# Opening loads in order of use, expert rows ahead of attention output, and 47 expert tiles in a two-layer transformer kernel

## Chip, cores and metric

One core of one Trainium2 chip. The metric is device time in microseconds (us) of one execution, the median of several runs. Engines: PE multiplies matrices (PEld is its weight load), DVE, ACT and POOL work on tiles, SP issues most DMAs on one queue (SPq).

## What is computed

Two layers over x of 8 sequences x 256 tokens x 256 numbers, all in float32. Layer 0 runs attention (16 heads of 16 with one shared key and value head, causal) and a SwiGLU of 704 hidden units with integer weight codes side by side on the same normalised input. Layer 1 runs attention with block-scaled codes (16 heads of 128) beside a mixture of 16 experts of 176 hidden units, two per token, plus a shared expert:

```python
xn = _layernorm(x)
x = x + _L0_attn_ref(xn, ...) + _L0_ffn_ref(xn, ...)
xn = _layernorm(x)
x = x + _L1_attn_ref(xn, ...) + _L1_ffn_ref(xn, ...)
```

## The kernel before, in words

Precision is kept by splitting float32 operands into a high part (an ACT copy to fp32r) and a low part (a DVE subtraction) and multiplying high x high, high x low and low x high. Every weight therefore has a raw load, a high copy and a low subtraction.

**Opening (`stage_layer0`, lines 143 to 279).** A block of its own holds the staging tiles, which lie where hidden and probability tiles come later. SP loads the block scales of layer 1 first (L206), then all weights of layer 0 and of the shared expert (L208), then the first x (L211). After that it writes the scaled block scales back to memory (L214) and refills one integer tile, `raw_int`, for `w_up` (L216) and for the shared weights (L219), each time when DVE has read it. POOL issues 17 loads of columns (L226), builds the constants and clears `k3`, `v_wide` and `q3` (L241). DVE multiplies the block scales (L261), converts `w_gate` and `w_up` (L264, L266), and, when ACT has made the high parts (L255), makes the low parts (L278). All engines meet at the end of the block; only then does the main program begin.

**Layer 0.** Four turns of 512 tokens; a turn has 24 units of attention. For the first turn a list `front` comes ahead of the units: x statistics (L668 to L673), the reciprocal root on POOL (L507), `xn` (L681), transposes (L945), queries (L847), keys and values (L957), and eight of twelve hidden products (L965). Queries are stored to scratch memory by SP (L437) and loaded back spread over heads (L445). SP works strictly in order: two chunks of layer 1's weight codes and scales (L412, L413), the next x (L430), query stores, query loads, then per unit a clear of the expert row buffer (L420), a store of finished weights (L424) and a load of the next chunk. POOL multiplies codes by scales (`split`, L514 to L518) and makes hidden low parts (L522). A unit is scores (L897, L899), a row maximum on DVE (L792), exponentials on ACT (L553), transposes (L907), high and low copies (L561, L796) and the product with values (L923 to L925).

**Second stage (`stage_second`).** 64 head steps (g) of layer 1's attention, all through `product3` (L1647). During steps 3 to 11 the tokens are routed; POOL then scatters token rows into tiles of 128 rows, one expert per tile, with 32 indirect DMAs (L1300). From step 16 on each head step has six numbered slots, and four slots in a row cycle through X (transpose rows, L1692), D (down product), H (transpose hidden, L1704) and U (up product) of successive tiles; a pair of steps takes 12 slots, three tiles. `after_slot` on ACT and DVE empties a slot's bank: for X, ACT makes `xTe` high (L1361) and DVE `xTe` low (L1453). In an even step slot 4 is an X: PE transposes the rows right behind the product with values, ACT and DVE first empty the attention output `oT` (L1420, L1446) and then the rows, and PE, after the next value projection, waits in `released` for the low rows before slot 5.

`SLOT_TILES` is rounded up to 48; the row buffer is cleared in 16 DMAs of three tiles.

Of the kernel before, what the change touches and what calls it, by code (L numbers as in the profile page):

```python
# [38 lines left out]
REP = P // HD0  # L39
TILES = TOKENS // P  # L40
# [13 lines left out]
def stage_layer0(nc, ctx, dram):  # L54
# [3 lines left out]
    DUP_H, DUP_S = 5 * P - HT[5], 2 * P - ST[2]  # L58
# [22 lines left out]
    qT = [q_both[:, i] for i in range(2)]  # L81
    xn1T = [sb(f"xn1T{i}", [P, DC, PAIR], R32) for i in range(2)]
    gated_s = sb("gated_s", [P, 2, PAIR])
    x1 = sb("x1", [P, TP, D])
# [23 lines left out]
    hT = [sb(f"hT{i}", [P, len(HT), PAIR], R32) for i in range(2)]  # L108
    pT = [sb(f"pT{i}", [P, 2, 512], R32) for i in range(2)]
    region_end = nc.sbuf_base  # L110
# [6 lines left out]
    bq = sb("bq", [P, DC])  # L117
    bk = sb("bk", [48, 1])
    bv = sb("bv", [P, 2, HD0])
    s_gate = sb("s_gate", [P, len(HT)])  # L120
    s_up = sb("s_up", [P, len(HT)])
# [18 lines left out]
    x_got = sem("x_got")  # L140

    nc.sbuf_base = region_stage
    with ExitStack() as staging:
        def stage(name, shape, dt=F32):
            return staging.enter_context(nc.sbuf_tensor(name, shape, dt))

        def stage_sem(name):
            return staging.enter_context(nc.semaphore(name))

        mask_f = stage("mask_f", [P, P])  # L150
        ones_f = stage("ones_f", [1, P])
        raw_qkv = stage("raw_qkv", [P, DC, QW])
        raw_o = stage("raw_o", [P, DC, D])
        raw_ob = stage("raw_ob", [1, D])
        raw_int = stage("raw_int", [P, DC, HID], I32)
        raw_down = stage("raw_down", [P, len(HT), D], I32)
        raw_s13 = raw_int[:].bitcast(F32)
        raw_s2 = stage("raw_s2", [P, len(ST), D])
        raw_gw = stage("raw_gw", [P, DC, EXPERTS])
        block_scales = stage("block_scales", [4 * FEAT // D, FEAT])  # L160
        scales_in = stage_sem("scales_in")
        scaled = stage_sem("scaled")
        scales_out = stage_sem("scales_out")
        raw_in = stage_sem("raw_in")
        gate_zero = stage_sem("gate_zero")
        columns_in = stage_sem("columns_in")
        const_ok = stage_sem("const_ok")
        pads_zero = stage_sem("pads_zero")
        prep_act = stage_sem("prep_act")
        prep_dve = stage_sem("prep_dve")  # L170
        block = staging.enter_context(nc.Block())

        loads = [
            (raw_qkv[:, :, 0:D], dram["WqkvT"][:, 0:D].rearrange("(c p) n -> p c n", p=P)),
            *[(raw_qkv[:, c, D:D + P].rearrange("p (r n) -> p r n", r=REP),
               dram["WqkvT"][c * P:(c + 1) * P, D:D + HD0].unsqueeze(1).to_broadcast([P, REP, HD0])) for c in range(DC)],
            (raw_qkv[:, :, D + P:], dram["WqkvT"][:, D + HD0:].rearrange("(c p) n -> p c n", p=P)),
            (raw_o[:], dram["out_wT"].rearrange("(c p) n -> p c n", p=P)),
            (raw_ob[:], dram["out_b"].rearrange("(a n) -> a n", a=1)),
            *[(bv[:, i, :], dram["Wqkv_b"][D + HD0:].rearrange("(a n) -> a n", a=1).partition_broadcast(P)) for i in range(2)],  # L180
            (s_down[:], dram["s_down"].rearrange("(a n) -> a n", a=1).partition_broadcast(P)),
            (raw_down[:, 0:5, :], dram["wdownT"][0:5 * P, :].rearrange("(m p) n -> p m n", p=P)),
            (raw_down[DUP_H:, 5, :], dram["wdownT"][5 * P:, :]),
            (raw_s2[:, 0:2, :], dram["sw2T"][0:2 * P, :].rearrange("(m p) n -> p m n", p=P)),
            (raw_s2[DUP_S:, 2, :], dram["sw2T"][2 * P:, :]),
            (raw_gw[:], dram["gate_wT"].rearrange("(c p) n -> p c n", p=P)),
            (raw_int[:], dram["wgateT"].rearrange("(c p) n -> p c n", p=P)),
        ]
        FIRST = 16 * len(loads)
        column_loads = [  # L190
            *[(bq[:, c:c + 1], dram["Wqkv_b"][c * P:(c + 1) * P].rearrange("(p a) -> p a", a=1)) for c in range(DC)],
            *[(bk[HD0 * i:HD0 * (i + 1), :], dram["Wqkv_b"][D:D + HD0].rearrange("(p a) -> p a", a=1)) for i in range(3)],
            *[(t[:, m:m + 1], dram[n][at:at + P].rearrange("(p a) -> p a", a=1))
              for t, n in ((s_gate, "s_gate"), (s_up, "s_up")) for m, at in enumerate(HT)],
        ]


        splits = [(raw_qkv[:, :, 0:D + P], w_qkv[0][:], w_qkv[1][:]), (raw_o[:], w_o[0][:], w_o[1][:]), (raw_ob[:], ob[0][:], ob[1][:]),
                  (raw_s2[:], w_s2[0][:], w_s2[1][:]),
                  (raw_gw[:], *[w_gate1[:, :, i * EXPERTS:(i + 1) * EXPERTS] for i in range(2)]),  # L200
                  (raw_qkv[:, :, D + P:], w_v[:, :, 0, :], w_v[:, :, 1, :]),
                  (raw_s13, w_s13[0][:], w_s13[1][:])]

        @block.sync
        def _(sp):
            sp.dma_start(block_scales[:], dram["w_scales"].rearrange("m a b n -> (m a b) n")).then_inc(scales_in, 16)  # L206
            for dst, src in loads:
                sp.dma_start(dst, src).then_inc(raw_in, 16)  # L208
            for half in range(2):
                a = half * TP // 2  # L210
                sp.dma_start(x_in[:, 0, a:a + TP // 2, :], dram["x"][a * P:(a + TP // 2) * P, :].rearrange("(t p) n -> p t n", p=P))\  # L211
                    .then_inc(x_got, 16)
            sp.wait_ge(scaled, 1)
            sp.dma_start(dram["scales"].rearrange("m a b n -> (m a b) n"), block_scales[:]).then_inc(scales_out, 16)  # L214
            sp.wait_ge(prep_dve, 1)
            sp.dma_start(raw_int[:], dram["wupT"].rearrange("(c p) n -> p c n", p=P)).then_inc(raw_in, 16)  # L216
            sp.wait_ge(prep_dve, 2)
            for i, n in enumerate(("sw1T", "sw3T")):
                sp.dma_start(raw_s13[:, :, SHARED * i:SHARED * (i + 1)],  # L219
                             dram[n].rearrange("(c p) n -> p c n", p=P)).then_inc(raw_in, 16)  # L220
            sp.wait_ge(scales_out, 16)

        @block.gpsimd
        def _(pool):
            for dst, src in column_loads:
                pool.dma_start(dst, src).then_inc(columns_in, 16)  # L226
            pool.memset(ident[:], 0.0).then_inc(const_ok, 1)
            pool.memset(mask_f[:], 0.0).then_inc(const_ok, 1)
# [11 lines left out]
            for padded in (k3, v_wide, q3):  # L240
                pool.memset(padded[:].bitcast(F32), 0.0).then_inc(pads_zero, 1)  # L241
# [1670 lines left out]
```

## Time and profile before

| | us |
|---|---|
| median of 3 runs (1234.35 to 1236.71) | 1235.36 |
| the profiled execution's own time | 1233.31 |
| its span in the trace | 1231.5 |

Of the span PE is busy 88%, DVE 68%, ACT 56%, POOL 40%. The profile divides the span into 40 slices; PE is idle in the first, and slices 19 and 20 show it at the lower clock. In most of the rest it is above 80%. A row of the trace gives the start, the duration, the engine, the line, what is written and read, and in brackets how long the engine had been idle and what released it.

### The profile page before, as it was taken

How to read it: one execution, taken by the hardware profiler on the slowest of the kernel's cores; microseconds unless marked ns; L12 is line 12 of the kernel's file. 1: busy time of each engine (PE TensorE's matmuls, PEld its weight loads, DVE VectorE, ACT ScalarE, POOL GpSimd, SP SyncE). 2: the span in 40 equal slices, each digit the busy share in tenths (PEclk: the TensorE clock that was granted, in tenths of full speed). 3: DMA queues.
4: the chain of work that ended last, by engine and by line, in shares of the span. 5: the costliest groups of instructions: out<-in, count | busy, mean ns of one | idle time of the engine just before them, and what ended most of it. 6: DMA issues, size and time to landing. Idle time of an engine off the chain costs nothing.

```text
span 1231.5 us, 21567 instructions
## 1 busy us (share of the span) xinstructions
PE 1088.1 (88%) x7522; PEld 995.3 (81%) x7522; DVE 834.4 (68%) x1613; ACT 685.9 (56%) x1918; POOL 495.5 (40%) x566
## 2 busy tenths in 40 slices
PE   0678899899888888999299999999999999999997
PEld 0477888878877767888199999999899999989996
DVE  3567578787666564887167766777777776767775
ACT  1276576567466433555156666666666666555553
POOL 6346365355366000004814434434343434388400
PEclk9989899999889999999599999999999999999999
DMA  6555763763855355653234445444444453333230
GB/s 167 106 141 173 154 199 115 175 198 121 174 158 170 113 156 149 199 180 103 85 100 125 129 125 184 131 137 135 124 149 136 155 149 114 94 104 104 69 104 18
DMA packets 148556, 166.87 MB, mean 136 GB/s; under 512 B 14081, under 2 KB 114722, under 8 KB 148386
## 3 DMA queue, kind: packets, MB, share of 16 engines
q1 hardware_dynamic: 144834, 157.10, 44.2%
q0 software_dynamic: 3616, 8.40, 2.1%
q8 instruction: 61, 1.00, 0.3%
q14 instruction: 45, 0.37, 0.1%
HBM read 116.70 MB, written 48.76 MB: 134 GB/s over the span
## 4 chain that ended last, share of the span: by engine, by line
PE 57%; DVE 18%; ACT 8%; DMA 4%; issue 4%; another core or an unknown queue 3%; SPq 2%; POOL 1%; DVEq 0%; POOLq 0%; ACTq 0%
PE ps_m L1647 22%; PE ps_s L1647 9%; PE ps_t L1647 4%; PE ps_b L1647 4%; DMA scales<-d_scales 3%; DVE probs_a L1623 3%; PE ps_c L1647 2%; PE ps_t L1763 2%; ACT probs L553 2%; PE ps_c L1763 2%; PE ps_b L847 2%; ACT probs_a L1412 2%; DVE neg_max_a L1615 2%; PE ps_t L907 1%
## 5 line engine op out<-in xcount | busy, mean ns | idle before, releaser
L1647 PE MATMUL ps_m<-xTa,w_qk 128*128 128x512 f32 x768 | 203.5, 404 | 21.0 <-issue 9.1
L1412 ACT ACTIVATE probs_a<-ps_s,neg_max_a 128x256 f32<-128x256 f32 x256 | 117.8, 472 | 174.1 <-DVE neg_max_a L1615 170.5
L1647 PEld LDWEIGHTS ps_m<-xTa,w_qk 128*128 128x128 f32 x768 | 139.2, 191 | 54.2 <-issue 15.8
L1615 DVE TENSOR_REDUCE neg_max_a<-ps_s 128x2 f32<-128x512 f32 x128 | 88.2, 691 | 80.3 <-PE ps_s L1647 49.7
L553 ACT ACTIVATE probs<-ps_s,neg_max 128x128 f32<-128x128 f32 (+1 forms) x256 | 104.6, 420 | 57.6 <-DVE neg_max L792 56.5
L1313 POOL CAST we_down<-raw_down_e 88x512 fp32r<-88x512 f32 x48 | 29.2, 608 | 230.4 <-DMA raw_down_e<-in_we_down 230.4
L1647 PE MATMUL ps_m<-w_v,xTa 128*128 128x256 f32 x768 | 108.2, 289 | 6.6 <-issue 6.5
L1647 PE MATMUL ps_t<-pTa,v 128*128 128x256 f32 x768 | 104.1, 284 | 1.4 <-issue 1.4
L1647 PE MATMUL ps_s<-kTa,qTa 128*128 128x256 f32 x768 | 103.0, 284 | 1.4 <-DVE kTa L1446 1.3
L561 ACT ACTIVATE pT<-ps_t 128x512 fp32r<-128x512 f32 x96 | 57.6, 600 | 81.1 <-PE ps_t L907 80.4
L1647 PEld LDWEIGHTS ps_m<-w_v,xTa 128*128 128x128 f32 x768 | 97.5, 192 | 5.9 <-issue 5.8
L1647 PEld LDWEIGHTS ps_t<-pTa,v 128*128 128x128 f32 x768 | 97.1, 191 | 2.0 <-issue 1.9
L1647 PEld LDWEIGHTS ps_s<-kTa,qTa 128*128 128x128 f32 x768 | 96.7, 191 | 2.2 <-DVE kTa L1446 2.0
L1309 POOL TENSOR_TENSOR we_up<-raw_up,we_up 128x704 fp32r<-128x704 f32 x48 | 81.8, 1704 | 33.0 <-ACT we_up L1355 32.8
L1623 DVE TENSOR_TENSOR probs_a<-probs_a,ps_s 128x512 f32<-128x512 f32 x128 | 88.0, 687 | 4.4
L514 POOL TENSOR_TENSOR parts<-codes,scales 128x256 fp32r<-128x256 f32 x64 | 47.8, 747 | 94.1 <-DMA scales<-d_scales 94.1
L1446 DVE SCALAR_TENSOR_TENSOR qTa<-ps_m,columns,qTa 128x512 fp32r<-128x512 f32 x64 | 47.9, 748 | 49.9 <-ACT qTa L1387 49.4
L796 DVE TENSOR_TENSOR pT<-ps_t,pT 128x512 fp32r<-128x512 f32 x96 | 65.6, 684 | 15.8 <-ACT pT L561 15.5
L1446 DVE SCALAR_TENSOR_TENSOR kTa<-ps_m,columns,kTa 128x512 fp32r<-128x512 f32 x64 | 48.0, 750 | 41.2 <-ACT kTa L1392 41.2
L792 DVE TENSOR_REDUCE neg_max<-ps_s 128x2 f32<-128x512 f32 (+1 forms) x96 | 65.3, 681 | 13.5 <-PE ps_s L899 13.5
L907 PE MATMUL ps_t<-ident,probs 128*128 128x128 f32 x384 | 61.8, 285 | 12.0 <-DVE pT L796 11.6
L1300 POOL DMA_INDIRECT d_xs<-rows_s,slot x32 | 31.8, 993 | 99.1 <-DVE slot L1510 89.6
(245 smaller groups left out, 2808.6 us busy)
## 6 DMA issues: line engine op xcount, KB each, us to landing
w_qk<-d_w_head SPq DMA_DIRECT2D x64, 512.0 KB
raw_up<-in_we_up SPq DMA_DIRECT2D x48, 352.0 KB, 3.6
d_w_head<-parts SPq DMA_DIRECT2D x128, 128.0 KB, 2.2
raw_down_e<-in_we_down SPq DMA_DIRECT2D x48, 176.0 KB
codes<-in_w_codes SPq DMA_DIRECT2D x64, 128.0 KB
scales<-d_scales SPq DMA_DIRECT2D x64, 128.0 KB
q<-d_q_scr SPq DMA_DIRECT2D x24, 256.0 KB, 6.6
d_xs<-zeros SPq DMA_DIRECT2D x16, 384.0 KB, 5.1
```

Source lines behind the costliest of these rows:

```text
L553: last = act.activation(probs[:, g % 3, a * w:(a + 1) * w], ps_s[g % 2][:, a * w:(a + 1) * w], ACT.Exp, bias=neg_max[:, g % 2, a:a + 1], s ...
L561: act.activation(pT[0][:, g % 2, :], ps_t[:], ACT.Copy).then_inc(t_high.sem, 1)
L792: dve.tensor_reduce(neg_max[:, g % 2, 0:nh], ps_s[g % 2][:].rearrange("p (h k) -> p h k", h=nh), AX.X, ALU.max, negate=True).then_inc(max_ ...
L796: dve.tensor_tensor(pT[1][:, g % 2, :], ps_t[:], pT[0][:, g % 2, :].bitcast(F32), ALU.subtract)\
L907: last = pe.transpose(ps_t[:, b * P:(b + 1) * P], probs[:, g % 3, b * P:(b + 1) * P], ident[:])
L1309: pool.tensor_tensor(we_up[1][:, b, :], raw_up[:, b, :], we_up[0][:, b, :].bitcast(F32), ALU.subtract).then_inc(up_ok, 1)
L1412: last = act.activation(probs[:, s, t, :], ps_s[s][:, t * SEQ:(t + 1) * SEQ], ACT.Exp, bias=neg_max[:, s, t:t + 1], scale=1.0, accum_out=s ...
L1446: dve.scalar_tensor_tensor(out=dst, in0=src, scalar=bias, in1=high.bitcast(F32), op0=ALU.add, op1=ALU.subtract).then_inc(signal, 1)
L1615: dve.tensor_reduce(neg_max[:, s, :], ps_s[s][:].rearrange("p (t k) -> p t k", t=2), AX.X, ALU.max, negate=True).then_inc(max_ok, 1)
L1623: dve.tensor_tensor(probs[:, s], probs[:, s], ps_s[s][:, 0:2].unsqueeze(2).to_broadcast([P, 2, SEQ]), ALU.mult)\
L1647: last = pe.matmul(out, lhs[i], rhs[j], start=start and n == 0, stop=stop and n == 2, skip_group_check=True)
L1763: last = pe.transpose(ps_t[s][:, (2 * k + t) * P:(2 * k + t + 1) * P], probs[:, s, t, k * P:(k + 1) * P], ident[:])
```

## The change

It replaces the opening block by instructions of the main program, swaps two steps of the expert work and drops one expert tile.

SP's order at the start is now: x (two halves), `w_qkv`, one tile `small` with all columns, `w_gate`, `w_up`, block scales, then the late weights (`w_down`, `w_o`, `out_b`, `w_s2`, `w_gw`, `w_s13`, `s_down`), each as one contiguous DMA from an input that the host laid out. Then SP waits until DVE has scaled the block scales, writes them, waits until they have landed, loads two chunks, and goes on with the query stores and loads; the load of the second x comes after them. The late weights are split at the end of units 1 to 7, one part a unit. `q3` is cleared by ACT (heads 0 to 7), DVE (8 to 11) and POOL (12 to 15). POOL's two first `split` calls come behind the hidden low parts of `front`.

```diff
 def sync(sp):
+        for half, landed in enumerate((x_half, x_got)):
+            a = half * TP // 2
+            sp.dma_start(x_in[:, 0, a:a + TP // 2, :], ...).then_inc(landed, 16)
+        for dst, name, landed in ((raw_qkv, "w_qkv", qkv_in), (small, "small", qkv_in), (raw_gate, "w_gate", gate_up_in),
+                                  (raw_up, "w_up", gate_up_in)):
+            sp.dma_start(dst[:], dram[name]).then_inc(landed, 16)
+        sp.dma_start(block_scales[:], dram["w_scales"].rearrange("m a b n -> (m a b) n")).then_inc(scales_in, 16)
+        late_loads = [(raw_down, "w_down"), (raw_o, "w_o"), (raw_ob, "out_b"), (raw_s2, "w_s2"), (raw_gw, "w_gw"), (raw_s13, "w_s13")]
+        for dst, name in late_loads:
+            sp.dma_start(dst[:], dram[name]).then_inc(late_in, 16)
+        sp.dma_start(s_down[:], ...).then_inc(late_in, 16)
         for i in range(2):
             sp.sem_inc(w_out[i].sem, 32)
-        sp.wait_ge(zero_ok, 1)
+        sp.wait_ge(scaled, 1)
+        sp.dma_start(dram["scales"].rearrange("m a b n -> (m a b) n"), block_scales[:]).then_inc(scales_out, 16)
+        sp.wait_ge(scales_out, 16)
         for n in range(2):
             load_chunk(n)
-        load_x(1)
         for c in range(DC):
             store_q(0, c)
         load_q(0, 0)
         load_q(0, 1)
+        load_x(1)
+        sp.wait_ge(zero_ok, 1)
...
 def gpsimd(pool):
+        for padded in (k3[:], v_wide[:], q3[:, Q_ZERO[1]:, :]):
+            pool.memset(padded.bitcast(F32), 0.0).then_inc(pads_zero, 1)
...
         inverse_root(0, TP)
+        lows(front)
         for n in range(2):
             split(n)
-        lows(front)
...
 def scalar(act):
+        act.activation(q3[:, 0:Q_ZERO[0], :]..., zeros[:]..., ACT.Copy)
+        act.wait_ge(qkv_in, 32)
+        for raw, (high, _), scale in qkv_parts:
+            act.activation(high, raw, ACT.Copy, scale=scale).then_inc(qkv_high, 1)
...
+            if LATE_AT <= g < LATE_AT + len(late_parts):
+                raw, (high, _) = late_parts[g - LATE_AT]
...
+                act.activation(high, raw, ACT.Copy).then_inc(late_high, 1)
...
 def vector(dve):
+        dve.memset(q3[:, Q_ZERO[0]:Q_ZERO[1], :].bitcast(F32), 0.0)
...
+        dve.tensor_scalar(var_eps[:, 0:TP], mv[:, 0:TP, 1], EPS, None, ALU.add).then_inc(var_ok, 1)
+        dve.wait_ge(scales_in, 16)
+        dve.tensor_scalar(block_scales[0:D // BLOCK, :], block_scales[0:D // BLOCK, :], HD1 ** -0.5, None, ALU.mult).then_inc(scaled, 1)
         normalise(0, tiles_of(x_in[:, 0]), tiles_of(xn), ln_done)
+        for n, (raw, (high, low), scale) in enumerate(qkv_parts):
+            dve.wait_ge(qkv_high, n + 1)
+            dve.scalar_tensor_tensor(out=low, in0=raw, scalar=scale, in1=high.bitcast(F32), op0=ALU.mult, op1=ALU.subtract)\
+                .then_inc(qkv_ready, 1)
...
         for item in front:
+            if item[0] == "q" and item[2] == 0:
+                dve.wait_ge(gate_up_in, 32)
+                for raw, w in ((raw_gate, w_gate), (raw_up, w_up)):
+                    dve.tensor_scalar(w[:], raw[:], ZERO_POINT, None, ALU.subtract).then_inc(gate_up_ready, 1)
             early_item(item)
...
+            if g == 0:
+                dve.wait_ge(late_in, 16 * LATE_LOADS)
+                dve.tensor_scalar(w_down[:], raw_down[:], ZERO_POINT, None, ALU.subtract).then_inc(down_ready, 1)
+            if LATE_AT < g <= LATE_AT + len(late_parts):
...
+                dve.tensor_tensor(low, raw, high.bitcast(F32), ALU.subtract).then_inc(late_ready, 1)
...
-SLOT_TILES = -(-(TOP_K * TOKENS + EXPERTS * (P - 1)) // P)
-SLOT_TILES += SLOT_TILES % 2
-SLOTS = SLOT_TILES * P
+SLOT_TILES = (TOP_K * TOKENS + EXPERTS * (P - 1)) // P
+CLEARED = -(-SLOT_TILES // (4 * TURNS))
+SLOTS = CLEARED * 4 * TURNS * P
...
 # on ACT, and in the same form on DVE
+            if E and not odd:
+                after_slot(slot(g, 4))
             if back:
                 act.wait_ge(o_full, g)
                 act.activation(oT[0][:], ps_t[0][:], ACT.Identity, bias=...).then_inc(o_high, 1)
-            if E:
-                after_slot(slot(g, 5 if odd else 4))
+            if E and odd:
+                after_slot(slot(g, 5))
```

## Rows read from the trace of the kernel before

**Rows 1.** Busy time by stretch: stretch, its length, each engine's busy time, clock, DMA

```profile
0.00:34.60 34.60, 0.00 (x0) 0.00 (x0) 12.46 (x15) 6.00 (x11) 20.36 (x33) 1.00 0.56 149
60.50:100.00 39.50, 31.44 (x209) 28.38 (x210) 26.04 (x50) 29.77 (x112) 20.56 (x26) 0.91 0.59 141
584.00:615.00 31.00, 9.10 (x30) 5.87 (x28) 4.29 (x9) 3.75 (x12) 25.19 (x29) 0.59 0.26 92
660.00:1054.00 394.00, 385.83 (x2812) 364.81 (x2811) 278.48 (x552) 254.28 (x652) 162.22 (x136) 1.00 0.45 139
```

**Rows 2.** Timeline of the opening, 0 to 40 us: start, duration, engine, line

```profile
4.15 1.22 DVE L261 TENSOR_SCALAR block_scales<-block_scales 8x2048 f32<-8x2048 f32 x1 [4.15 <-DMA block_scales<-in_w_scales]
...
14.62 6.91 POOL L241 MEMSET q<- 128x8192 f32 x1
17.94 4.34 DVE L264 TENSOR_SCALAR w_gate<-raw_int 128x1408 fp32r<-128x1408 int32 x1 [12.58 <-DMA raw_int<-in_wgateT]
...
26.42 0.89 DVE L266 TENSOR_SCALAR w_up<-raw_int 128x1408 fp32r<-128x1408 int32 x1 [4.13 <-DMA raw_int<-in_wupT]
...
34.99 1.41 DVE L668 BATCH_NORM_STATS2 stats<-x_in 128x6 f32<-128x256 f32 x4 [0.69 <-PEq L143]
...
38.19 1.38 DVE L681 TENSOR_SCALAR xn<-x_in,mv,rstd 128x256 f32<-128x256 f32 x4 [1.18 <-POOL rstd L507]
```

**Rows 3.** Timeline of the first products and the query path, 37 to 75 us

```profile
42.36 5.91 PE L847 MATMUL ps_m<-xnT,w_qkv 128*128 128x512 f32 x18 [1.41 <-DVE xnT L689]
...
46.05 0.75 DVE L691 SCALAR_TENSOR_TENSOR sT<-ps_m,bq,sT 128x512 fp32r<-128x512 f32 x1 [3.74 <-ACT sT L568]
...
51.28 2.79 SPq L445 DMA_DIRECT2D q<-d_q_scr  x6
...
60.84 0.56 PE L899 MATMUL ps_s<-k,q 128*128 128x128 f32 x4
...
62.40 1.28 DVE L792 TENSOR_REDUCE neg_max<-ps_s 128x4 f32<-128x512 f32 x2
```

**Rows 4.** DMA from 0 to 40 us: GB/s in 40 slices of 1 us

```profile
GB/s 0 82 210 226 136 74 213 15 43 224 305 284 252 230 253 295 376 354 117 8 0 0 0 54 321 346 0 0 124 352 245 0 0 0 0 10 143 116 74 230
```

**Rows 5.** DMA from 46 to 62 us: GB/s in 40 slices of 0.4 us, and the query loads

```profile
GB/s 0 0 0 0 215 340 343 346 67 13 312 361 338 287 0 59 210 284 110 100 110 136 136 118 110 100 110 128 136 108 105 110 105 105 100 102 105 105 102 123
...
q<-d_q_scr SPq DMA_DIRECT2D x6, 256.0 KB, 9.3
```

**Rows 6.** Busy time of L255 (ACT), then of L278 (DVE), behind the splits of w_qkv

```profile
28.60:34.60 6.00, 3.16 (x6) 1.00 0.33 113
...
29.74:34.60 4.86, 3.62 (x6) 1.00 0.19 69
```

**Rows 7.** Groups by line, 27.5 to 34.6 us: the conversion of w_down on DVE

```profile
L272 DVE TENSOR_SCALAR w_down<-raw_down 128x1536 fp32r<-128x1536 int32 x1 | 1.0, 951 | 0.0
```

**Rows 8.** Who waited for whom, 655 to 1080 us: total, times, longest

```profile
PE ps_c L1647 <- DVE xTe L1453: 8.1, 15, 0.5
```

**Rows 9.** Timeline of an even head step with expert slots, 791 to 818 us

```profile
809.46 0.37 ACT L1361 ACTIVATE xTe<-ps_c 128x256 fp32r<-128x256 f32 x1
809.65 0.34 DVE L1459 SCALAR_TENSOR_TENSOR h_fe<-ps_m,gated_e 128x176 f32<-128x176 f32 x1
809.90 0.74 DVE L1446 SCALAR_TENSOR_TENSOR oT<-ps_t,columns,oT 128x512 fp32r<-128x512 f32 x1
...
811.03 0.95 PE L1647 MATMUL ps_c<-we_down,hTe 88*128 88x256 f32 x6 [0.54 <-DVE xTe L1453]
```

**Rows 10.** Chain that ended last, 786 to 840 us: one tile's pieces

```profile
796.21 0.22 PE ps_m L1704 x2
...
797.87 0.96 PE ps_c L1647 x6
...
800.21 0.22 PE ps_s L1692 x2
...
801.81 0.69 PE ps_s L1647 x6
```

More of the change, by code:

```diff
@@ L39 @@
 REP = P // HD0
+SMALL = DC + 1 + 2 * len(HT) + 2 * HD0
 TILES = TOKENS // P
@@ L116, in stage_layer0 @@
     w_v = sb("w_v_l0", [P, DC, 2, HD0], R32)
[L117 to L121, printed above, removed]
+    small = sb("small", [P, SMALL])
+    bq, bk = small[:, 0:DC], small[0:48, DC:DC + 1]
+    s_gate, s_up = (small[:, DC + 1 + i * len(HT):DC + 1 + (i + 1) * len(HT)] for i in range(2))
+    bv = small[:, SMALL - 2 * HD0:].rearrange("p (i d) -> p i d", i=2)
     half_gate = sb("half_gate", [P, len(HT)])
@@ L1627, in _ @@
                 flush(l0_step, g, 4 if odd else 3)
+            if E and not odd:
+                after_slot(slot(g, 4))
             if back:
@@ L1630, in _ @@
                 low(oT[1][:], ps_t[0][:], oT[0][:], columns[:, 2, (g - 1) % H:(g - 1) % H + 1], o_done)
-            if E:
-                after_slot(slot(g, 5 if odd else 4))
+            if E and odd:
+                after_slot(slot(g, 5))
             flush(l0_step, g, 5 if odd else 4)
@@ L1879, with tiled @@
     g = lambda name: _np.asarray(inputs[name])
+    wqkv, bqkv = g("L0_attn_Wqkv_w").T, g("L0_attn_Wqkv_b")
+    chunked = lambda w: w.reshape(DC, P, -1).transpose(1, 0, 2)
+    def tiled(w, at, padding):
+        tiles = _np.stack([w[a:a + P] for a in at], 1)
+        tiles[0:at[-2] + P - at[-1], -1] = padding
+        return tiles
     halves = lambda w, rows: w.reshape(DC, HEADS1 // 2, rows, D).transpose(0, 2, 1, 3).reshape(DC, rows, FEAT)
@@ L1883 @@
         "x": g("L0_attn_x").reshape(TOKENS, D),
[L1884 to L1888 removed]
+        "w_qkv": chunked(_np.concatenate([wqkv[:, 0:D], _np.tile(wqkv[:, D:D + HD0], (1, REP)), wqkv[:, D + HD0:]], 1)),
+        "small": _np.concatenate([bqkv[0:D].reshape(DC, P).T, _np.tile(bqkv[D:D + HD0], REP).reshape(P, 1),
+                                  *[_np.stack([g(f"L0_ffn_s_{n}")[at:at + P] for at in HT], 1) for n in ("gate", "up")],
+                                  _np.tile(bqkv[D + HD0:], (P, 2))], 1),
+        "w_o": chunked(g("L0_attn_out_w").T), "out_b": g("L0_attn_out_b").reshape(1, D),
+        "w_gate": chunked(g("L0_ffn_wq_gate").T), "w_up": chunked(g("L0_ffn_wq_up").T),
+        "w_down": tiled(g("L0_ffn_wq_down").T, HT, int(ZERO_POINT)), "s_down": g("L0_ffn_s_down"),
         "w_codes": _np.stack([g(f"L1_attn_w{m}_codes").reshape(DC, P, FEAT) for m in "qkv"] +
```

250 lines of the change are left out of this document (104 added, 146 removed).

## Prediction, made before the changed kernel ran

> **What bounds the kernel now.** I read the busy time by stretch first, then the timeline of the opening, then who waited for whom in the expert steps, then the chain that ended last. The stretches show where time lies that PE does not use. In the first 34.6 us PE does nothing at all: DVE works 12.46 us, ACT 6.00, POOL 20.36 [rows 1]. From 660 to 1054 us, the stretch of the experts, PE is busy 385.83 of 394 us [rows 1], so only fewer products or fewer of the short waits can help there. Between 584 and 615 us PE works 9.10 of 31 us while POOL sends the token rows out [rows 1]; the change does not touch the code there. The units of layer 0 are mixed: from 60.5 to 100 us PE is busy 31.44, ACT 29.77 and DVE 26.04 of 39.5 us [rows 1].
>
> **The opening: what is removed.** Before, the first `xn` starts at 38.19 us, because it lies behind the end of a block that holds all weights [rows 2]. Afterwards x is loaded first, but in DVE's order the wait for the block scales stands between the statistics and `xn`. So that load sets the start, and I cost it. Ahead of it on SP's queue lie x (512 KB), `w_qkv` (400), `small` (24), `w_gate` and `w_up` (704 each); with its own 256 KB that is 2600 KB, 2.66 MB. What rate? In the long stretch of loads from 9 to 18 us the slices show 224 to 376 GB/s, mean 286; the lone `w_up` and the last loads, which have long rows, reach 346 and 352 [rows 4]. The new loads are whole tiles with rows of 1 KB to 8 KB, nearer to these; I take 320. First bytes move in the slice from 1 us [rows 4]; say 1.75 us, since its 82 GB/s is a quarter of a slice at that rate. 1.75 + 2.66/0.32 = 10.05, plus 0.4 to the signal (`w_up`: last bytes in the slice ending at 26, DVE starts at 26.42 [rows 2, 4]) is 10.45. Scaling takes 1.22 us [rows 2], so `xn` starts at 11.7.
>
> What is hidden below that: x itself (0.52 MB at that rate) lands before 5 us, its statistics take 2.0 us (34.99 to 38.19 less the wait of 1.18 for POOL's root), the root those 1.18 [rows 2]. The clears: `q3` cost POOL 6.91 us for 16 heads [rows 2]; its quarter is 1.7, ACT has half and is idle until `w_qkv` lands, DVE a quarter ahead of x. Beside POOL's clear the `w_gate` conversion took 4.34 us, the same shape alone 0.89 [rows 2]: a DVE instruction may stand until POOL's fills end. Even then (the fills, 1.7 for `q3` and less for the rest, end near 6 us, and DVE's own clear follows) statistics and root end near 11 us, just under the scaling. If the scales came early, this would be late next.
>
> Behind `xn` DVE has three low parts of `w_qkv` and `w_v` (800 columns; at the query's 0.75 us for 512 [rows 3], 1.2 us) and three tiny ones ahead of the low parts of `xnT`; those wait for PE and ACT in that time anyway, so of some 1.7 us I charge 0.5. The two conversions of 0.89 us stand ahead of the first query's low part, but the first query takes PE and ACT 3.7 us (42.36 to 46.05 [rows 3]), which covers them. So the products that began at 42.36 begin at 42.36 - (38.19 - 11.7) + 0.5 = 16.4: **26.0 us gained**.
>
> **SP's order.** Everything on the query path stands behind the new wait for the scales to be written. SP issues that write at 11.7. Ahead in its queue are the late loads, 2257 KB or 2.31 MB: 10.05 + 7.2 = 17.25, then 0.26 MB and a landing of 1 to 2 us: about 19.3. The four chunk issues take 1.9 us (six query loads took 2.79 [rows 3]), so SP reaches the query store at 21.2; the first query is ready at 46.80 - 26.0 = 20.8. Before, the loads of the queries ran from 51.28 at about 105 GB/s [rows 3, 5], 768 KB for the first sequence, hence until about 60; the scores came at 60.84, but the row maximum on DVE only at 62.40, when the last hidden tile was done [rows 3]. So 0.6 us of lateness finds cover: 0. The second x comes behind the query loads and is wanted eleven units later: 0. The first two `split` calls move behind three hidden low parts; the stores that wait for them come some 10 us later against the units, behind query loads (1.57 MB at 105 GB/s) that fill the queue until about 67 anyway [rows 5]: 0, up to 2.
>
> **The late weights.** What was done in the opening now stands in units 0 to 7: ACT 3.16 us, DVE 3.62 + 0.95 [rows 6, 7]. Bounds: nothing, if it all falls into waits, and 7.7, if each lies on the path. ACT is busy 75% of that stretch [rows 1]; I charge ACT's 3.16 at that share, 2.4, and DVE's nothing, as its copies follow ACT's by a unit: **+2.4**.
>
> **Expert rows.** In each even step PE waits 0.54 us for the low rows; 15 such waits are 8.1 us, and a sixteenth has another name [rows 8]. In the timeline ACT has `xTe` at 809.46, DVE ends `h_fe` at 809.99, then does `oT` until 810.64 and only then the rows, and PE starts at 811.03, 0.4 us on [rows 9]. With rows first, DVE needs 809.99 + 0.4 = 810.4, and PE's value projection ends at 811.03 - 0.54 = 810.49. The wait goes but for some hundredths: 16 x 0.51 = **-8.2**. `oT` ends 0.4 us later; PE wants it only in the next step, behind a down product and two projections. Next late would be PE itself.
>
> **47 tiles.** One X, D, H and U fewer on a full PE: 0.22 + 0.96 + 0.22 + 0.69 [rows 10] = **-2.1**. The buffer's clears stay 16 of three tiles.
>
> **Sum.** -26.0 + 2.4 - 8.2 - 2.1 = -33.9 on the profiled execution's 1233.31 gives 1199.4. The median of the runs shown is 2.05 us higher, so against it 1201.5. About 0.2%, 2.5 us, is what can be told from no change.
>
> **Rivals.** *Slow loads.* At the 210 GB/s that the slices from 1 to 18 us average [rows 4], the scales land at 14.8, `xn` starts at 16.0, the written scales land at 27.8, and SP reaches the query store at 29.7, not 25.1: a gain of 21.7 less 4.0 (0.6 is covered), so 1233.31 - 17.7 + 2.4 - 10.3 = 1207.7, on the median 1210. For it: the old opening ran so. Against: it had thousands of tiny rows. At the other end, with scales that land about 3.3 us after their issue, at 7 us, as when they went first (4.15 [rows 2]), the root decides: some 28.5 gained, 1199.
>
> *The row order gives nothing*, because something else that `released` or the down product waits for is late next: 1209.7. For it: a wait for several things shows only the last. Against: the wait and the end of DVE's low rows fit to 0.05 us [rows 9].
>
> *The stall at 584 us moves.* PE issues slowly there with nothing shown that it waits for; were this its instruction stream being late behind the scattered rows, a program shifted by a few instructions could lose 10 us more or less of the 31 [rows 1]: 1191 or 1211. The Trainium skill (Runtime: NRT & Kernel Launch, Instruction fetch mechanics) calls crossing a block of instructions mostly hidden; by that rule the stall would not shift, and the sum stays as it is. The 9.10 us of work in 31 are at least not hidden time.
>
> *Slower.* SP's wait for the written scales is the one place that could cost more than all gains. 5.23 MB must pass before it ends. The gains elsewhere are 7.9 us; the scores come late enough to eat them when SP reaches the query store at 46.8 + 7.9 + 0.6 = 55.3, that is, at about 104 GB/s. Just that rate stands in the rows for loads into few partitions [rows 5]; beyond it the kernel is slower, at 95 GB/s by 5 us: 1240. Against: loads into all partitions never ran so slowly for long [rows 4].
>
> **Chances.** Forecast 0.68 (its own range 1196 to 1207), slow loads 0.12, no gain from the order 0.08, stall moved 0.08, slower 0.03, no change 0.01. Leaving out a tenth on either side, the range is 1193 to 1213. Faster 0.96, same 0.01, slower 0.03.
>
> **What would show it.** Right: the scaling of the block scales starting at 10 to 11 us, `xn` at about 11.7, the first query product near 16.4, the first row maximum near 36.5; no wait of PE for `xTe` among the long ones; 47 loads of expert weights. Wrong: DVE idle for the scales beyond 13 us, SP at the query store after the query is done by more than a microsecond, ACT's copies pushing unit after unit, or a new wait of PE for `oT`.

## The result, and the profile after

The changed kernel takes 1201.1 us (median of 8 runs, 1197.6 to 1205.55); the kernel before, on the same chip, 1235.26 (8 runs). The ratio is 0.9721, 95% interval 0.9693 to 0.975: faster by 34 us, where 1201.5 was forecast. The profiled execution took 1198.99 us, with a span of 1197.3. A second set of runs of the same kernel on another chip (e11 below) gives 0.9723 (0.9699 to 0.9747). One run of e5 that took 1350.35 us at a granted clock of 0.75, where its others have 0.96 to 0.97, is left out of its ratio. The granted clock of PE differs between executions in several places, as the last section shows, and shifts the later stages by several us; so small effects are read from stages of a profile, not from totals alone.

The timeline of the opening of the changed kernel answers to [rows 2] and [rows 3]:

```profile
3.69 1.44 DVE L728 BATCH_NORM_STATS2 stats<-x_in 128x6 f32<-128x256 f32 x4 [0.25 <-DMA x_in<-in_x]
...
3.76 1.80 POOL L419 MEMSET q<- 128x2048 f32 x1
...
12.50 1.22 DVE L735 TENSOR_SCALAR block_scales<-block_scales 8x2048 f32<-8x2048 f32 x1 [6.66 <-DMA block_scales<-in_w_scales]
...
17.84 5.04 PE L820 MATMUL ps_m<-xnT,w_qkv 128*128 128x512 f32 x18 [1.46 <-issue]
...
18.61 0.33 SPq L306 DMA_DIRECT2D codes<-in_w_codes  x1
...
22.37 2.45 SPq L331 DMA_DIRECT2D d_q_scr<-sT  x4
27.06 2.79 SPq L339 DMA_DIRECT2D q<-d_q_scr  x6
```

VectorE idles 6.66 us for the block scales, which land at 12.47 where 10.45 was forecast; the first query product starts at 17.84 (16.4 forecast, 42.36 before). The chain of waits from 8 to 45 us shows what then sets the first scores:

```profile
3.76 8.71 DMA block_scales<-in_w_scales
...
12.50 1.22 DVE block_scales L735
...
23.70 3.34 DMA d_q_scr<-sT
...
27.94 8.41 DMA q<-d_q_scr
...
37.50 0.70 DVE neg_max L757
```

It runs through the store of the queries and their loading back: 8.41 us for the 768 KB of the first half. The first row maximum starts at 37.50 (36.5 forecast, 62.40 before).

In the expert steps, the timeline of an even step answers to [rows 9]:

```profile
786.34 0.39 ACT L1349 ACTIVATE xTe<-ps_c 128x256 fp32r<-128x256 f32 x1 [0.45 <-PE ps_c L1684]
...
786.89 0.34 DVE L1449 SCALAR_TENSOR_TENSOR h_fe<-ps_m,gated_e 128x176 f32<-128x176 f32 x1
787.15 0.41 DVE L1443 TENSOR_TENSOR xTe<-ps_c,xTe 128x256 fp32r<-128x256 f32 x1
...
787.48 0.74 DVE L1436 SCALAR_TENSOR_TENSOR oT<-ps_t,columns,oT 128x512 fp32r<-128x512 f32 x1
...
787.62 0.97 PE L1639 MATMUL ps_c<-we_down,hTe 88*128 88x256 f32 x6
```

The low rows now come ahead of `oT`, and the down product has no idle time noted before it. The list of who waited for whom, 625 to 1050 us, has lost the entry of [rows 8]; all that is left of PE's waits is

```profile
PE ps_s L1639 <- POOL we_up L1297: 1.5, 2, 0.8
PE ps_m L1639 <- DVE probs_a L1613: 0.4, 1, 0.4
PE ps_m L1639 <- DVE hTe L1453: 0.3, 1, 0.3
```

The first of these is new: twice, PE comes to a tile before GpSimd has its weights.

To follow where the time came from, take the start of each layer-0 unit's row maximum, and of ScalarE's copy of the query rows in each of the 64 head steps of layer 1, in the profile of before, less the same in another kernel. Each column but the first is such a gain in us; a term that costs nothing later stays in all columns to its right.

| kernel | ratio (95%) | unit 0 | unit 8 | unit 12 | unit 48 | unit 95 | step 16 | step 47 | step 63 |
|---|---|---|---|---|---|---|---|---|---|
| changed | 0.9721 (0.9693-0.975) | 24.9 | 22.2 | 22.1 | 21.4 | 19.6 | 19.7 | 28.6 | 32.8 |
| e11, the same | 0.9723 (0.9699-0.9747) | 23.9 | 21.0 | 19.4 | 19.4 | 21.6 | 16.8 | 25.9 | 29.9 |
| e1 | 0.9815 (0.9781-0.9849) | 23.4 | 19.9 | 19.8 | 19.7 | 19.3 | 14.2 | 13.8 | 18.1 |
| e2 | 0.9779 (0.9745-0.9812) | 23.1 | 20.7 | 18.2 | 16.5 | 13.2 | 10.9 | 20.4 | 21.3 |
| e3 | 0.9732 (0.9698-0.9766) | 22.8 | 20.4 | 20.4 | 16.0 | 17.0 | 14.7 | 24.5 | 28.5 |
| e4 | 0.9711 (0.9678-0.9744) | 23.7 | 20.6 | 19.0 | 21.3 | 18.6 | 16.1 | 25.6 | 29.8 |
| e5 | 0.9722 (0.9694-0.975) | 24.7 | 21.1 | 18.6 | 18.1 | 20.0 | 17.7 | 27.3 | 31.1 |
| e6 | 0.9726 (0.9701-0.9751) | 29.8 | 24.9 | 24.3 | 16.8 | 14.7 | 15.0 | 24.4 | 28.9 |
| e7 | 0.9717 (0.9692-0.9741) | 23.4 | 20.3 | 19.0 | 18.6 | 16.7 | 16.8 | 25.8 | 29.5 |
| e8 | 0.9732 (0.9707-0.9758) | 24.4 | 24.3 | 23.4 | 19.8 | 17.7 | 16.9 | 26.6 | 30.9 |
| e9 | 0.9676 (0.9648-0.9705) | 29.7 | 27.8 | 26.0 | 23.0 | 23.0 | 18.0 | 27.2 | 31.5 |
| e10 | 0.9712 (0.9687-0.9737) | 23.7 | 20.8 | 19.2 | 18.0 | 16.2 | 13.7 | 23.8 | 28.1 |

### The profile page after: what moved, and what is told of

It is laid out like the page before. It is cut to its first block, busy times and chain, and to the rows that moved or that the text cites. A ratio compares the mean times of both kernels' runs of the same rounds, so it can differ in the third digit from the quotient of the medians.

```text
span 1197.3 us, 21474 instructions
## 1 busy us (share of the span) xinstructions
PE 1085.0 (91%) x7506; PEld 993.0 (83%) x7506; DVE 832.1 (70%) x1611; ACT 688.6 (58%) x1916; POOL 480.3 (40%) x544
## 4 chain that ended last, share of the span: by engine, by line
PE 63%; DVE 15%; ACT 7%; DMA 5%; issue 4%; another core or an unknown queue 3%; SPq 2%; POOL 1%; DVEq 0%; ACTq 0%; POOLq 0%
PE ps_m L1639 25%; PE ps_s L1639 10%; PE ps_t L1639 6%; PE ps_b L1639 4%; ACT probs L472 2%; PE ps_t L1755 2%; PE ps_b L820 2%; PE ps_c L1639 2%; PE ps_c L1755 2%; DVE neg_max L757 2%; DMA scales<-d_scales 2%; PE ps_t L884 2%; DVE pT L761 1%; PE ps_m L967 1%
## 5 line engine op out<-in xcount | busy, mean ns | idle before, releaser
L1639 PE MATMUL ps_m<-xTa,w_qk 128*128 128x512 f32 x768 | 202.8, 402 | 20.5 <-DVE v L1458 10.9
L433 POOL TENSOR_TENSOR parts<-codes,scales 128x256 fp32r<-128x256 f32 x64 | 50.7, 792 | 82.3 <-DMA scales<-d_scales 82.1
```

The source lines that it names most:

```text
L433: pool.tensor_tensor(parts[0][:, b, :], codes[:, b, :], scales[:, b, :], ALU.mult).then_inc(w_own, 1)
L1639: last = pe.matmul(out, lhs[i], rhs[j], start=start and n == 0, stop=stop and n == 2, skip_group_check=True)
```

## Experiments

All are edits of the changed kernel. e1 to e4, e5 to e8 and e9 to e11 ran together, each group with its own runs of the kernel before.

**e1: the attention output first again.**

```diff
-            if E and not odd:
-                after_slot(slot(g, 4))
             if back:
...
-            if E and odd:
-                after_slot(slot(g, 5))
+            if E:
+                after_slot(slot(g, 5 if odd else 4))
```

> The changed kernel with attention output again emptied ahead of the expert rows in even steps. Theory (the row order is worth PE's wait for the low rows, 16 times): the wait of 0.5 us for xTe comes back 16 times, the pair of head steps goes from 25.2 back to 25.8 us, and the time is 8 to 10 us above the changed kernel's 1201 (1209 to 1211). Rival (the pairs became shorter because the weights or the other work moved): no more than 2 us above it.

Measured: ratio 0.9815. The gain stays flat over the expert steps, 14.2 at step 16 and 13.8 at step 47, where the changed kernel goes from 19.7 to 28.6 and e11 from 16.8 to 25.9. The list of waits, 625 to 1050 us, has the old entry back:

```profile
PE ps_c L1635 <- DVE xTe L1441: 8.2, 15, 0.5
```

So the row order is worth 9.2 to 9.5 us net (8.8 or 9.1, and the 0.4 that e1 loses), all of it in that stage. The ratios differ by 0.0094, some 12 us, with intervals of some 4 us to either side of each; the 2 to 3 us beyond the stage are within them. In the two profiles e1 is behind at step 16 already, in code that the edit doesn't touch.

**e2: 48 tiles.**

```diff
-SLOT_TILES = (TOP_K * TOKENS + EXPERTS * (P - 1)) // P
+SLOT_TILES = 48
```

> The changed kernel with 48 expert tiles. Theory (a tile costs its products alone): 2.1 us above the changed kernel, and the head steps from 48 on differ only by those. Rival (the tail gained more, because the shorter expert work also moved the gathers against PE's steps 47 to 51, where the changed kernel gained 4.25 us): about 4 us above it.

Measured: ratio 0.9779. From step 47 to step 63 this kernel gains 0.9, the changed kernel 4.2 and e11 4.05; the tile is thus worth 3.1 to 3.3 us, not the 2.1 of its four pieces. Near the end PE waits longer again for the scaled probabilities, 2.4 us in one wait where the changed kernel has 0.4; why one tile's absence shortens that wait was not tried. The ratios differ by 0.0058, some 7 us, again with intervals of some 4 us to either side; in this profile the rest lies ahead of step 16, in code that is the same.

**e3: the scaling of the block scales behind the products.** The wait and the scaling move from ahead of `normalise` to just ahead of the conversions in VectorE's order.

```diff
-        dve.wait_ge(scales_in, 16)
-        dve.tensor_scalar(block_scales[0:D // BLOCK, :], block_scales[0:D // BLOCK, :], HD1 ** -0.5, None, ALU.mult).then_inc(scaled, 1)
         normalise(0, tiles_of(x_in[:, 0]), tiles_of(xn), ln_done)
...
             if item[0] == "q" and item[2] == 0:
+                dve.wait_ge(scales_in, 16)
+                dve.tensor_scalar(block_scales[0:D // BLOCK, :], block_scales[0:D // BLOCK, :], HD1 ** -0.5, None, ALU.mult).then_inc(scaled, 1)
                 dve.wait_ge(gate_up_in, 32)
```

> The changed kernel with DVE's scaling of the block scales moved from ahead of xn to ahead of the two weight conversions. Rival (xn alone sets the start, and it waits for the scales): xn starts at about 7.1 instead of 13.6 us, and the first row maximum comes 6.5 us earlier. Theory (behind xn SP's order is late next: it writes the scales, waits, and loads two chunks before it stores a query): SP reaches the query store at about 20.7 us whatever PE has done, the first row maximum gains 1 to 2 us, and the time 1 to 2 us.

Measured: `xn` at 7.01 and the first query product at 11.23, over 6 us earlier than in the changed kernel, but SyncE, still behind the written scales, issues the query stores at 21.65 and the loads at 28.55; PE waits 9.3 us for the queries, and the first row maximum is at 39.61. An `xn` that is earlier by itself buys nothing.

**e4: the block scales loaded right behind x, the late weights issued behind the write of the scales.** Two blocks of SyncE's list change places.

```diff
+        sp.dma_start(block_scales[:], dram["w_scales"].rearrange("m a b n -> (m a b) n")).then_inc(scales_in, 16)
...
-        sp.dma_start(block_scales[:], dram["w_scales"].rearrange("m a b n -> (m a b) n")).then_inc(scales_in, 16)
...
-        for dst, name in late_loads:
-            sp.dma_start(dst[:], dram[name]).then_inc(late_in, 16)
...
         sp.wait_ge(scaled, 1)
...
+        for dst, name in late_loads:
+            sp.dma_start(dst[:], dram[name]).then_inc(late_in, 16)
```

> The changed kernel with the block scales loaded right behind x and the late weights issued behind the write of the scales. Theory (the load of the scales sets xn, their write sets the query store): both come about 6 us earlier, xn at about 7.3 us as the root then decides, the first row maximum 4.5 to 6 us earlier, the time 4 to 6 us below the changed kernel. Rival (the queue is full either way, and what goes first only delays the weights): the first row maximum gains less than 2 us, because w_qkv or the hidden weights come late in turn.

Measured: scaling at 6.66, `xn` at 7.96, first query product at 12.18, and the query stores issued at 16.71, 5.7 us ahead of the changed kernel. But SyncE's queue in the timeline reads

```profile
16.71 4.20 SPq L331 DMA_DIRECT2D d_q_scr<-sT  x4
27.51 2.79 SPq L339 DMA_DIRECT2D q<-d_q_scr  x6
```

10.8 us pass between the two lines (4.7 in the changed kernel), since the loads wait until the stores have landed, and these now come behind 2.3 MB of late weights and the loads of the two chunks. In e9 below, with the chunks still ahead of the stores but the late weights behind them, the same stretch takes 5.8 us. The first row maximum is at 38.69. The Trainium skill (DMA: Bandwidth & Descriptors, Queues, rings and completion order) says that each DMA engine takes the descriptors of a ring in order; these lines agree in so far as what is issued ahead holds up the stores, wanted or not.

**e5: chunk loads behind the queries.**

```diff
-        sp.wait_ge(scales_out, 16)
-        for n in range(2):
-            load_chunk(n)
         for c in range(DC):
             store_q(0, c)
         load_q(0, 0)
         load_q(0, 1)
+        sp.wait_ge(scales_out, 16)
+        for n in range(2):
+            load_chunk(n)
```

> Undoes one part: SP issues the loads of the first two weight chunks (and its wait for the written scales) behind the stores and loads of the queries instead of ahead of them. In the changed kernel the chunk loads are issued at 18.61 to 20.72 us, the query stores at 22.37, and the loads of the queries only at 27.06, landing at 36.35. Theory (the stores and loads of the queries wait in SP's DMA queue behind what was put there before them, so the first scores depend on the queue and not on the normalisation): the stores land some 2.5 to 3 us after their issue, the loads are issued at about 24, the first row max comes 2.5 to 3.5 us earlier (about 34 where the changed kernel has 37.5), the splits of POOL come 8 to 15 us later without being waited for, and the total is 2 to 3 us under the changed kernel. Rival (the round trip takes its 14 us by itself, whatever is ahead of it): first row max unchanged within 1 us, total the same. Second rival (the chunks are needed): PE's or ACT's steps 0 to 6 wait for POOL's splits and the total is 3 to 8 us more.

Measured: the first row maximum at 37.73, ratio 0.9722: no change. The stores are issued at 22.38 and the loads at 26.61, only 0.45 earlier, so the chunk loads were not what held them. PE's wait for the queries is 0.5 us; the chain goes elsewhere, as in e11 below.

**e6: scales early, and the queries ahead of everything else.** As e4, with the late weights behind the loads of the first query half, and the second half and the chunks behind those.

```diff
...
+        for c in range(DC):
+            store_q(0, c)
+        load_q(0, 0)
+        for dst, name in late_loads:
+            sp.dma_start(dst[:], dram[name]).then_inc(late_in, 16)
...
+        load_q(0, 1)
         sp.wait_ge(scales_out, 16)
         for n in range(2):
             load_chunk(n)
...
```

> As e4_scales_early (block scales right behind x), but with everything else taken out of the way of the queries: the stores of the queries come right behind the write of the scales, then the loads of the first half of the queries, then the late weights (2.3 MB), then the second half, then the chunks. Theory (queue ahead of the queries binds): query product at about 12, stores issued at 16 to 17 and landed by 20, first row max at 26 to 30 us instead of 37.5 to 39; unit 0 then waits for the late weights until about 34 to 38, so that unit 1 gains less, about 5 to 8 us by unit 12, and the total is 4 to 8 us under the changed kernel. Rival (loads into the 16-partition query rows run at some 105 GB/s and share with the late weights): first row max at 33 or later, and the wait for the converted down weights at the end of unit 0 takes the rest back: total within 2 us of the changed kernel.

Measured: both sides early at once, and the first row maximum comes at 32.61; the gain at unit 0 is 29.8. Then it is lost: 24.3 at unit 12, 18.7 at unit 18, ratio 0.9726. The chain from 60 to 112 us names the taker:

```profile
70.19 3.67 DMA scales<-d_scales
...
73.92 0.76 POOL parts L433
...
74.75 0.72 POOL codes L435
...
75.55 0.72 POOL parts L437
76.28 0.67 POOL rstd L426
76.94 1.24 POOL hT L441
...
78.43 0.55 PE ps_m L961
```

The chunks were issued last; GpSimd's splits of them stand ahead of its low half of the hidden rows, and PE needs that half before the first attention output and down product. In the changed kernel, where the chunks come first, this wait is off the path; but the margin is small, since e3 and e9, also with the chunks first, show the same chain at the same place and lose 2.6 and 1.6 us at unit 15 (e6 5.6).

**e7: GpSimd clears all of `q3`.**

```diff
-        for padded in (k3[:], v_wide[:], q3[:, Q_ZERO[1]:, :]):
+        for padded in (k3[:], v_wide[:], q3[:]):
...
-        act.activation(q3[:, 0:Q_ZERO[0], :].rearrange("p h (a n) -> p (h a) n", n=D),
-                       zeros[:].unsqueeze(1).to_broadcast([P, Q_ZERO[0] * PAIR // D, D]), ACT.Copy)
...
-        dve.memset(q3[:, Q_ZERO[0]:Q_ZERO[1], :].bitcast(F32), 0.0)
```

> Undoes one part: POOL alone clears the padded query rows (8192 columns, 6.91 us in the kernel before) instead of POOL, ScalarE and VectorE (1.80, 3.62 and 1.76 us). Theory (hidden: the scaling of the block scales starts at 12.50 us on its load, and the normalisation stands behind it): POOL's fill ends at about 10.7, its inverse root at about 12.1, VectorE's normalisation at 13.6 as now, first row max within 0.7 us, total within 2 us of the changed kernel. Rival (clearing over three engines is what brings the opening forward): inverse root after 13.6, everything behind it later by the excess, 1 to 6 us more in the total.

Measured: the scaling starts at 12.77 (12.50 in the changed kernel, 12.76 in e11), row maximum at 38.98 (37.50 and 38.54), ratio 0.9717. Clearing over three engines is hidden behind the scales' load. It is not free: beside GpSimd's longer fill one small instruction of VectorE takes 5.33 us, where it took 0.26 in the changed kernel, and the idle time before the scaling shrinks from 6.66 to 1.81 us:

```profile
5.63 5.33 DVE L730 TENSOR_SCALAR var_eps<-mv 128x4 f32<-128x4 f32 x1
12.77 1.21 DVE L732 TENSOR_SCALAR block_scales<-block_scales 8x2048 f32<-8x2048 f32 x1 [1.81 <-DMA block_scales<-in_w_scales]
```

The prediction had this as a possibility for the changed kernel, with the root done near 11 us; there the instruction ran beside a short fill and the root was done by 7.0.

**e8: the late weights' copies in units 9 to 15.**

```diff
-    OUT_WEIGHTS, LATE_AT, LATE_LOADS = 2, 1, 7
+    OUT_WEIGHTS, LATE_AT, LATE_LOADS = 2, 9, 7
```

> Moves the six copies and subtractions of the late weights from units 1 to 7 to units 9 to 15; the opening is that of the changed kernel. In the changed kernel 2.8 us of the opening's gain are lost between the row max of unit 0 and that of unit 12. Theory (the copies of ScalarE, 3.16 us in all, push the units they are put in): the gain over the kernel before stays at its opening value (within 0.7 us) through unit 8 and falls by 2 to 3 us between units 9 and 16; total as the changed kernel. Rival (the loss is that of DMA waits or hand-overs after the opening, not of the copies): the gain falls by 2 to 3 us in units 0 to 8 as before and by up to 3 us again in units 9 to 16; total 0 to 3 us more.

Measured: through unit 8 the gain stays at its opening value, 24.36 to 24.34, where the changed kernel loses 2.7 and e11 2.85. So the copies are that loss. The granted clock is not: in units 0 to 8 it is 0.81 in the kernel before and here, 0.74 and 0.76 in the two profiles of the changed kernel, but 0.82 in e10 below, which has the copies in these units and loses 2.8. Between units 10 and 18 this kernel then loses 4.1 and stands where the others stand; total 0.9732.

**e10: the copies done twice**, with the same values, in units 1 to 12.

```diff
-                  *[(raw_s13[:, c, :], [w[:, c, :] for w in w_s13]) for c in range(DC)]]
-    OUT_WEIGHTS, LATE_AT, LATE_LOADS = 2, 1, 7
+                  *[(raw_s13[:, c, :], [w[:, c, :] for w in w_s13]) for c in range(DC)]] * 2
+    OUT_WEIGHTS, LATE_AT, LATE_LOADS = 8, 1, 7
```

> Doubles one cost: the copies and subtractions of the late weights are done twice (the same values again), in units 1 to 12 instead of 1 to 7. ScalarE's six copies take 3.73 us in the changed kernel and VectorE's six subtractions 4.69 us. Theory (they stand on the chain of layer 0, which goes through VectorE's three wide ones): against the changed kernel a further 2.5 to 4.7 us lost by unit 14, and the total up by as much. Rival (they fall into waits and the 2.8 us lost between units 0 and 12 have another cause): within 1 us of the changed kernel at unit 18 and in the total.

Measured: from unit 0 to unit 18 it loses 5.5 (23.68 to 18.14), e11 on the same chip 4.3 (23.86 to 19.58): the second set costs 1.3 us, half of the least that was expected, and nothing in the ratio (0.9712). So most of a second set falls into waits.

**e11: the changed kernel again.**

> The changed kernel itself, unedited, so that the two others of this call have it on the same chip, and so that a second profile shows how much of the stages of layer 0 repeats. If the losses after the opening are part of the kernel, the gain over the kernel before is 24 to 25 us at unit 0, 21 to 22.5 at unit 12 and 19 to 20 at the end of layer 0 again; if they are those of DMA waits that differ from execution to execution, the opening repeats within 1 us and the value at the end of layer 0 lies anywhere between the 13 and the 20 that the other kernels with the same opening showed. Stage of the experts: 0.65 us for each pair of steps and 3.2 to 4.3 us at its end, within 0.3 us of the first profile.

Measured: the opening 1.0 us less than the first profile, the experts' stage 9.1 (8.8), the end 4.05 (4.24). Units 8 to 10 lose 1.6 us here and 0.02 there, and the ends of layer 0 differ by 2.0 the other way. The chain of its opening differs too:

```profile
35.05 0.76 DVE gated L647
...
36.38 0.68 ACT gated L519
...
37.08 0.70 DVE gated L642
...
37.87 0.75 DVE gated L647
38.62 0.61 DVE neg_max L757
```

Here the row maximum stands in VectorE's order behind the last of the hidden tiles that are worked off before unit 0, in pairs of 2.8 us. PE's wait for the queries is 0.9 us. The hidden tiles are later here than in the first profile because PE is slower behind `xn`: its first 18 products take 6.31 us, there 5.04. Two paths thus reach the first scores within about a microsecond: the queries by way of SyncE's queue, and the hidden tiles from `xn`. That is why e3, e4 and e5, which shorten only one from end to end, gain nothing.

**e9: both paths early, chunks first.** Scales right behind x; then write, chunk loads, query stores, first query loads, the down weights with a semaphore of their own, second query loads, late weights; copies in units 4 to 10.

```diff
...
         for n in range(2):
             load_chunk(n)
         for c in range(DC):
             store_q(0, c)
         load_q(0, 0)
+        sp.dma_start(raw_down[:], dram["w_down"]).then_inc(down_in, 16)
         load_q(0, 1)
+        late_loads = [(raw_o, "w_o"), (raw_ob, "out_b"), (raw_s2, "w_s2"), (raw_gw, "w_gw"), (raw_s13, "w_s13")]
+        for dst, name in late_loads:
+            sp.dma_start(dst[:], dram[name]).then_inc(late_in, 16)
...
```

> A version meant to beat the changed kernel: block scales loaded and scaled right behind x, the two chunk loads and then the query stores and the first query loads with nothing else ahead of them in SP's queue, the down weights by themselves behind these, the other late weights last, and their copies in units 4 to 10 instead of 1 to 7. Theory (e4 gained nothing because 2.3 MB of late weights stood between the query stores and their landing; e6 gained nothing because the chunks came late and POOL's splits, in front of its low halves of the hidden rows, then stood on the path from 59 to 78 us): first row max at 31 to 33 us as in e6 (32.6), splits no later than in the changed kernel, gain over the changed kernel 4 to 6 us at unit 0 and 3 to 6 us at unit 18 and in the total. Rival (layer 0 takes its time from something else, the row of waits between its engines, and gives any earlier start back): 4 to 6 us at unit 0, under 1.5 us at unit 18 and in the total.

Measured: ratio 0.9676 (0.9648 to 0.9705), medians 1201.9 against 1205.84 for e11 on the same chip; against e11 it gains 5.8 us at unit 0, 4.4 at unit 18, 3.7 at unit 48 and 1.3 at unit 95. Its ratio is the lowest, by 4 to 6 us, but its interval overlaps that of the changed kernel, and the profiled spans of e9 and e11 are alike (1200.2 and 1200.1); that it is faster is likely, not shown. Part of what it loses is the chunk stream again: 1.6 us at unit 15, by the chain that e6 showed. Its third chunk is late from the start:

```profile
33.88 8.59 SPq L318 DMA_DIRECT2D d_w_head<-parts  x2
42.51 0.64 SPq L306 DMA_DIRECT2D codes<-in_w_codes  x1
```

The issue of the first two stores of finished chunks takes 8.59 us (0.92 in the changed kernel), and the third chunk's load comes after it, at 42.51 (39.56 there). All that was just put into the queue stands ahead; that this is the reason was not tried.

## Why the prediction was right, point by point

**Opening, forecast -26.0: 24.9 and 23.9 in two profiles.** The block scales landed at 12.47, not 10.45; that step, 2.66 MB at 320 GB/s, missed by 2.0 us. The miss builds up in the loads ahead: worked in the same way `w_qkv`, `w_gate` and `w_up` would land at 5.1, 7.4 and 9.65, and they landed at 5.5, 8.3 and 11.5. In e4, with only x (0.52 MB) ahead of the scales, the same working (1.75 + 0.79/0.32 + 0.4) gives 4.6 and they landed at 6.6, again 2.0 late, though only 0.9 of it was x's. So the misses do not grow with the bytes alone, and a single rate does not give the landings; what makes them late was not tried. A row that warned of it was at hand: 4.15 when the load went first [rows 2], where the working would give 3.0. The forecast kept that value only for a rival. Half of the miss was made up: 0.5 us since the first query product followed `xn` after 4.2 us instead of 4.7, and, net, 0.4 more at the row maximum, which before stood behind the last hidden tile (62.40, scores at 60.84 [rows 3]) and now starts 0.6 us after its scores.

**SyncE's order, forecast 0: right.** It reached the query stores with the first query's rows (22.37), the chunks issued at 18.61 (19.3 forecast). That the row maximum also depends on the last hidden tile was in the forecast as cover of 0.6 us; e11 shows it as the path itself.

**Late weights, forecast +2.4: 2.7 and 2.85 by unit 8**, shown by e8. The size fits, the engine doesn't, as far as the chain shows it, so that the fit is in part luck: VectorE's subtractions, charged with nothing, are the larger part of the chain in these units, ScalarE's copies the smaller. The chain of the changed kernel from 44 to 64 us:

```profile
50.19 1.02 DVE w_s L808
...
53.17 0.68 ACT w_s L579
...
56.05 0.80 DVE w_s L808
...
60.63 1.21 DVE w_s L808
```

**Expert rows, forecast -8.2: 8.8 and 9.1 between steps 16 and 47**, shown by e1. The mechanism is as forecast, and so is the margin: the low rows end at 787.56, PE starts at 787.62 (0.06, forecast 0.09). A pair of steps gains 0.65 rather than 0.51; where the other 0.14 comes from was not tried. PE's two new waits for GpSimd's `we_up`, 1.5 us, take some back; the forecast named no wait there, since it took PE itself as the next bound.

**47 tiles, forecast -2.1: 3.1 to 3.3**, shown by e2; the term left out what the tile's work did to a neighbouring wait. The stage from step 47 to 63 gains 4.2, more than the tile, as 1.0 of it, between steps 50 and 51, is in e2's profile too: the kernel before has a clock of 0.78 there, from 1078 to 1084 us, and no kernel with the change falls below 1.00 in that place.

**What the sum had no term for**: between unit 12 and step 16 the first profile loses 2.4 us, e11 2.7. The terms and the end, -24.9 + 2.7 - 8.84 - 4.24 with 1.43 more behind step 63, come to -36.7; with those 2.4 they make the -34.3 by which the two profiled executions differ. Neither the 2.4 nor the 1.4 is a fixed part of the change: the last section shows both coming and going with the granted clock, and the 1.4 stands in five of the twelve profiles only. That the total met the forecast to half a microsecond is therefore in part luck: a smaller opening and unforeseen losses against larger gains from rows and tiles.

**The rivals.** Slow loads: in part. The scales landed at 12.47, about midway between the forecast's 10.45 and this rival's 14.8; but SyncE reached the query stores at 22.37, not 29.7, and the opening gained 24 to 25 us, not 17.7. The order giving nothing: no, by e1. The stall at 584 us moving: not by the 10 us of the rival; in the first profile the gain is 19.56 at step 8 and 19.61 at step 13, behind it. By the rule quoted for that rival it would not shift, and in the first profile it didn't; e11 loses 1.7 there. (In the profile of the kernel before, one slice of the 40, from 585 to 616 us, shows the lower clock, not two.) The wait of SyncE as a loss: no, 4.9 us from write to chunk loads.

## What to carry to other kernels

When an opening is shortened, find the second path to the same instruction before costing the first: here queries and hidden tiles arrive within a microsecond, and three edits that sped up one alone gave nothing. Give a queue in program order the order of need for every later reader, too: weights that were merely "early" held back stores, and chunks that were merely "late" stopped PE at 78 us, long after the opening. For a load that something waits for, bytes by a stream's best rate give too early a landing: here the loads behind x came 0.5 to 2.0 us later than that.

## What the runs showed of the hardware that was not expected

The same kernel twice, by stretch of the profile (length, busy time of PE, PEld, DVE, ACT and POOL, then granted clock, DMA share, GB/s); first the changed kernel's first profile, then e11's:

```profile
60.00:64.00 4.00, 0.82 (x6) 0.81 (x7) 3.63 (x5) 1.57 (x6) 3.84 (x4) 1.00 0.47 130
64.00:68.00 4.00, 3.55 (x28) 3.25 (x27) 3.12 (x5) 2.87 (x10) 2.25 (x4) 1.00 0.43 126
```

```profile
60.00:64.00 4.00, 0.88 (x8) 0.68 (x6) 3.46 (x5) 1.76 (x4) 3.84 (x5) 1.00 0.44 131
64.00:68.00 4.00, 3.64 (x15) 3.28 (x16) 2.26 (x4) 2.18 (x9) 2.79 (x5) 0.59 0.43 127
```

PE is busy for only 0.8 to 0.9 of 4 us in both, and afterwards has the full clock (2.4 GHz) in one and 0.59 of it in the other, mostly the lower level of 1.2 GHz. In just this place, units 8 to 10, e11 loses the 1.6 us that the first profile doesn't. The others fall in line: e1, e3, e6 and e8, at 1.00 from 64 to 68 us, lose nothing there; e2, e4, e5, e7 and e10, at 0.50 to 0.71, lose 1.2 to 2.1; e9, which is at these units earlier, has 0.67 from 57.5 to 62 us and loses 1.8. The Trainium skill (TensorE: Matmul & The Clock Gate, What's actually happening) calls the number of slow matmuls at the start of a kernel run-variable; these rows show the like in the middle of one.

The same holds further on, where no edit reaches. From the last unit of layer 0 to step 8, in the kernel before, in the first profile and in e11:

```profile
423.00:537.00 114.00, 98.68 (x655) 87.44 (x656) 76.71 (x148) 50.41 (x130) 1.40 (x6) 0.99 0.53 160
403.00:517.00 114.00, 98.29 (x653) 87.06 (x654) 76.71 (x147) 50.04 (x130) 1.65 (x7) 0.99 0.51 158
401.00:518.00 117.00, 101.31 (x654) 90.12 (x655) 76.85 (x148) 50.14 (x130) 1.64 (x7) 0.96 0.51 155
```

At 0.96 the same work takes PE 3 us longer. e1, e5 and e9, also at 0.96, lose 2.7 to 3.0 us there, e8, at 0.97, 1.5, and the seven at 0.99 at most 0.4. From step 8 to 13, past the stall, the seven profiles at 0.83 lose 1.6 to 1.8 and the five at 0.84, like the kernel before, nothing. Between unit 12 and the end of layer 0 the first profile, at 0.95, loses 2.5 against the kernel before, at 0.96, and e11, at 0.97, gains 2.2. Behind step 63 five profiles, at 0.93 to 0.96, gain 1.4 and seven, at 0.87 to 0.93, nothing. What sets the clock in each execution was not tried. A single profile thus carries a spread of several us that no edit explains, and the table's columns from unit 95 on should be compared only as differences over a stage.
